# A recommender tower: layer 1 from one float32 product to three float32r passes, with a moved schedule

## The edit

Layer 1's four float32 products become three float32r passes each. For that `w0` is kept as a high and a low part. VectorE writes a product into a PSUM bank (`z_bank`, in the place of `x_bank`), ScalarE copies its float32r high part out, VectorE subtracts to get the low part, and only then is the next product written to that bank. The base of x goes into layer 1's own bank, between the sum of one tile and the first pass of the next. The steps of the side work move: two of the four products of tile t+2 stand late in tile t, the rest early in the tile that follows. Layer 1's passes stand at steps 6 to 10. The second half of a block's transposes uses a `d_bank` instead of layer 1's bank.

```diff
-BASE_AT, Z_AT, SQUARE_AT, STACK_AT = 0, (1, 2, 4, 5), (6, 7), 9
-X_AT, P_AT, P_LO_AT, SUM1_AT, SUM2_AT, KEEP_AT = 5, 10, 11, 12, 13, 14
-L1_AT = (0, 1, 0, 1, 0, 1, 0, 1, 1)
+P_AT, P_LO_AT, SUM1_AT, BASE_AT = 10, 10, 11, 12
+Z_AHEAD_AT, Z_AT = (13, 15), (1, 3)
+SPLIT_AHEAD_AT, SPLIT_AT = (14,), (0, 2, 4)
+SQUARE_AT, STACK_AT, X_AT, SUM2_AT, KEEP_AT = (5, 6), 7, 8, 9, 14
+FOLD1_AT, FOLD2_AT = (5, 6), (10, 12)
+L1_AT = (0, 0, 0, 0, 0, 0, 3, 3, 3, 3, 1)
...
-        z = sb("z", [P, 2, CHUNKS, C])
+        z_hi = sb("z_hi", [P, CHUNKS, C], F32R)
+        z_lo = sb("z_lo", [P, CHUNKS, C], F32R)
...
-        x_bank = ctx.enter_context(nc.psum_tensor("x_bank", [P, C], F32))
-
-        turn_banks = (a_bank[2][:, :, :].rearrange(flat), l1_bank[:, :])
+        z_bank = ctx.enter_context(nc.psum_tensor("z_bank", [P, C], F32))
+
+        turn_banks = (a_bank[2][:, :, :].rearrange(flat), d_bank[2][:, :, :].rearrange(flat))
...
                 act.wait_ge(loaded[par], 80 * (u + 1))
-                wait(act, stack_ready, t)
-                nc.scalar.activation(x_bank[:, :], xb[:, par, 0, :], ACT.Copy).then_inc(base_in_psum, 1)
+                wait(act, sum1_added, t)
+                nc.scalar.activation(l1_bank[:, :], xb[:, par, 0, :], ACT.Copy).then_inc(base_in_psum, 1)
+
+            def high_part(t, k):
+
+                act.wait_ge(z_ready, CHUNKS * t + k + 1)
+                nc.scalar.activation(z_hi[:, k, :], z_bank[:, :], ACT.Copy).then_inc(z_hi_ready, 1)
...
                 if k == 0:
                     dve.wait_ge(base_in_psum, t + 1)
-                    wait(dve, l1_done, t - 1)
-                nc.vector.tensor_tensor(z[:, par, k, :], x_bank[:, :], xb[:, par, k + 1, :],
+                    wait(dve, stack_ready, t)
+                else:
+                    dve.wait_ge(z_lo_ready, CHUNKS * t + k)
+                nc.vector.tensor_tensor(z_bank[:, :], l1_bank[:, :], xb[:, par, k + 1, :],
                                         ALU.mult).then_inc(z_ready, 1)
 
+            def products_low(t, k):
+
+                dve.wait_ge(z_hi_ready, CHUNKS * t + k + 1)
+                nc.vector.tensor_tensor(z_lo[:, k, :], z_bank[:, :], z_hi[:, k, :].bitcast(F32),
+                                        ALU.subtract).then_inc(z_lo_ready, 1)
...
-            def layer1(t, k, par, b_turned):
-
-                if k == 0:
-                    pe.wait_ge(turned_out, 2 * (b_turned + 1))
-                    wait(pe, sum1_added, t)
+            def layer1(t, n, par):
+
+                k, part = n // 3, n % 3
+                if n == 0:
+                    pe.wait_ge(z_ready, CHUNKS * (t + 1))
                 if k < CHUNKS:
-                    pe.wait_ge(z_ready, CHUNKS * t + k + 1)
-                    nc.tensor.matmul(l1_bank[:, :], w0[:, k, :], z[:, par, k, :], start=k == 0, stop=False)
+                    pe.wait_ge(z_lo_ready, CHUNKS * t + k + 1)
+                    w, m = ((w0h, z_hi), (w0l, z_hi), (w0h, z_lo))[part]
+                    nc.tensor.matmul(l1_bank[:, :], w[:, k, :], m[:, k, :], start=n == 0, stop=False)
```

More of the change, by code:

```diff
@@ L72, in build_cin_tower @@
         w1l = sb("w1l", [P, F, N], F32R)
-        w0 = sb("w0", [P, CHUNKS, N])
+        w0h = sb("w0h", [P, CHUNKS, N], F32R)
+        w0l = sb("w0l", [P, CHUNKS, N], F32R)
         w0_stack = sb("w0_stack", [3 * F, N], F32R)
@@ L115, in build_cin_tower @@
         mixed_flat = mixed[:, :, :].rearrange(flat)
-        w0_flat = w0[:, :, :].rearrange(flat)
-        w0b = mixed_flat[:, 0:CHUNKS * N]
-        w0c = mixed_flat[0:F, CHUNKS * N:CHUNKS * N + N]
+        w0 = mixed_flat[:, 0:CHUNKS * N]
+        w0b = mixed_flat[:, CHUNKS * N:2 * CHUNKS * N]
+        w0c = mixed_flat[0:F, 2 * CHUNKS * N:2 * CHUNKS * N + N]
         h1 = scaled[:, :, :].rearrange(flat).rearrange("p (c b) -> p c b", b=B)
@@ L149, in build_cin_tower @@
         ids_moved = sem("ids_moved")
+        w0_summed = sem("w0_summed")
         w0_hi_ready = sem("w0_hi_ready")
@@ L159, in build_cin_tower @@
         z_ready = sem("z_ready")
+        z_hi_ready = sem("z_hi_ready")
+        z_lo_ready = sem("z_lo_ready")
         squared = sem("squared")
@@ L225, in _ @@
             sp.dma_start(ids_all[:, :, :], ids.rearrange("(t p) f -> p t f", p=P)).then_inc(ids_in, 16)
-            sp.dma_start(w0_flat, w0_pairs.rearrange("p k n -> p (k n)")).then_inc(w0_in, 16)
+            sp.dma_start(w0, w0_pairs.rearrange("p k n -> p (k n)")).then_inc(w0_in, 16)
             sp.dma_start(w0b, w0_swapped.rearrange("p k n -> p (k n)")).then_inc(w0_in, 16)
@@ L362, in _ @@
         def _(act):
-            act.wait_ge(w0_in, 48)
+            act.wait_ge(w0_summed, 1)
+            nc.scalar.activation(w0h[:, :, :].rearrange(flat), w0, ACT.Copy)
             for q in range(2):
@@ L402, in base @@
                 act.wait_ge(loaded[par], 80 * (u + 1))
-                wait(act, stack_ready, t)
-                nc.scalar.activation(x_bank[:, :], xb[:, par, 0, :], ACT.Copy).then_inc(base_in_psum, 1)
+                wait(act, sum1_added, t)
[3 more added lines that the diff above has]
+                nc.scalar.activation(z_hi[:, k, :], z_bank[:, :], ACT.Copy).then_inc(z_hi_ready, 1)
             def square(t, step, par):
                 if step == 0:
-                    act.wait_ge(z_ready, CHUNKS * (t + 1))
-                    nc.scalar.activation(x_bank[F:2 * F, :], xb[F:2 * F, par, 0, :], ACT.Square).then_inc(squared, 1)
+                    act.wait_ge(z_lo_ready, CHUNKS * (t + 1))
+                    nc.scalar.activation(z_bank[F:2 * F, :], xb[F:2 * F, par, 0, :], ACT.Square).then_inc(squared, 1)
                 else:
-                    wait(act, l1_done, t - 1)
                     nc.scalar.activation(z_stack[:, par, :], xb[0:3 * F, par, 0, :], ACT.Square).then_inc(squared, 1)
@@ L428, in tile @@
                         base(t + 2, u + 1, par)
+                    if there(t + 2) and at in SPLIT_AHEAD_AT:
+                        high_part(t + 2, SPLIT_AHEAD_AT.index(at))
+                    if there(t + 1) and at in SPLIT_AT:
+                        high_part(t + 1, len(SPLIT_AHEAD_AT) + SPLIT_AT.index(at))
                     if there(t + 1) and at == X_AT:
                         copy_x(t + 1, 1 - par)
-                    if there(t + 2) and at in SQUARE_AT:
-                        square(t + 2, SQUARE_AT.index(at), par)
+                    if there(t + 1) and at in SQUARE_AT:
+                        square(t + 1, SQUARE_AT.index(at), 1 - par)
                     if there(t + 1) and at == P_AT:
@@ L478, in _ @@
             base(0, 0, 0)
+            for k in range(CHUNKS):
+                high_part(0, k)
             for step in range(SQUARES):
                 square(0, step, 0)
+            layer1_out(0, 0)
             base(1, 0, 1)
-            layer1_out(0, 0)
-            for step in range(SQUARES):
-                square(1, step, 1)
+            for k in range(len(SPLIT_AHEAD_AT)):
+                high_part(1, k)
             act.wait_ge(w1_ready, 1)
@@ L520, in _ @@
             most, rest = slice(0, (CHUNKS - 1) * N), slice((CHUNKS - 1) * N, CHUNKS * N)
-            nc.vector.tensor_tensor(w0_flat[:, most], w0_flat[:, most], w0b[:, most], ALU.add)
+            nc.vector.tensor_tensor(w0[:, most], w0[:, most], w0b[:, most], ALU.add)
             for q in range(3):
                 rows = slice(F * q, F * (q + 1))
-                nc.vector.tensor_tensor(w0_flat[rows, rest], w0_flat[rows, rest], w0b[rows, rest], ALU.add)
+                last = nc.vector.tensor_tensor(w0[rows, rest], w0[rows, rest], w0b[rows, rest], ALU.add)
+            last.then_inc(w0_summed, 1)
             dve.wait_ge(w0_hi_ready, 1)
+            nc.vector.tensor_tensor(w0l[:, :, :].rearrange(flat), w0, w0h[:, :, :].rearrange(flat).bitcast(F32),
+                                    ALU.subtract)
             nc.vector.tensor_tensor(w0_stack[2 * F:3 * F, :], w0c, w0_stack[0:F, :].bitcast(F32),
@@ L539, in products @@
                     dve.wait_ge(base_in_psum, t + 1)
-                    wait(dve, l1_done, t - 1)
-                nc.vector.tensor_tensor(z[:, par, k, :], x_bank[:, :], xb[:, par, k + 1, :],
+                    wait(dve, stack_ready, t)
+                else:
+                    dve.wait_ge(z_lo_ready, CHUNKS * t + k)
+                nc.vector.tensor_tensor(z_bank[:, :], l1_bank[:, :], xb[:, par, k + 1, :],
                                         ALU.mult).then_inc(z_ready, 1)
+            def products_low(t, k):
+                dve.wait_ge(z_hi_ready, CHUNKS * t + k + 1)
+                nc.vector.tensor_tensor(z_lo[:, k, :], z_bank[:, :], z_hi[:, k, :].bitcast(F32),
+                                        ALU.subtract).then_inc(z_lo_ready, 1)
             def stack_low(t, par):
                 dve.wait_ge(squared, SQUARES * (t + 1))
-                nc.vector.tensor_tensor(z_stack[F:2 * F, par, :], x_bank[F:2 * F, :],
```

(37 more changed lines are left out.)

## The program it belongs to

```python
def _cin_forward(inputs, filters):        # inputs: b x 32 x 32
    x0 = prev = inputs
    outs = []
    for W in filters:                     # two layers, 128 features each
        z = jnp.einsum('bhd,bmd->bhmd', x0, prev)
        b, h, m, d = z.shape
        z = z.reshape(b, h * m, d)
        cur = jax.nn.relu(jnp.einsum('bpd,pn->bnd', z, W[0]))
        prev = cur
        outs.append(cur)
    return jnp.sum(jnp.concatenate(outs, axis=1), axis=-1)
...
h = jnp.concatenate([z, dense_ctx], axis=1)
h = jnp.maximum(h @ W_top1 + b_top1, 0.0)
h = jnp.maximum(h @ W_top2 + b_top2, 0.0)
y = h @ W_top3
```

## The kernel as it stood

| what | value |
| --- | --- |
| time, median of 3 runs | 1850.54 us (1849.88 to 1851.49) |
| profiled execution: its own time, its span | 1849.7 us, 1847.9 us |
| TensorE matmul busy | 1724.1 us, 93% |
| VectorE busy | 1458.4 us, 79% |
| ScalarE busy | 1360.8 us, 74% |
| GpSimd busy | 1486.9 us, 80% |
| chain that ended last, by engine | TensorE 67%, VectorE 11%, issue 8%, GpSimd 7%, ScalarE 3%, DMA 2% |

### One profiled run, no edit

How to read it: one execution, slowest core, us unless ns; L and a number is a source line. 1 busy time by engine, 2 the same in 40 slices (tenths; PEclk the granted TensorE clock), 3 DMA queues, 4 the chain that set the end, 5 groups by cost and what they waited for, 6 DMA issues and landing times.

```text
span 1847.9 us, 32969 instructions
## 1 busy us (share of the span) xinstructions
PE 1724.1 (93%) x6904; PEld 1292.0 (70%) x6904; DVE 1458.4 (79%) x4673; ACT 1360.8 (74%) x4479; POOL 1486.9 (80%) x1166
## 2 busy tenths in 40 slices
PE   0299999999999999999999999999999999999998
PEld 0177777777767777677767777677776777777775
DVE  1178888888878888888878888788887888888885
ACT  1168877887768777787768777787777877778784
POOL 7657899889887998878987898878987777777773
PEclk9999999999999999999999999999999999999999
DMA  2312111211111121121111111111211211111100
GB/s 71 99 73 75 46 47 60 73 49 47 58 50 60 57 60 49 43 75 52 46 54 64 51 52 60 45 63 60 60 45 48 73 43 44 57 58 51 32 1 0
DMA packets 68204, 99.29 MB, mean 54 GB/s; under 512 B 8642, under 2 KB 25570, under 8 KB 68099
## 3 DMA queue, kind: packets, MB, share of 16 engines
q1 hardware_dynamic: 59906, 94.11, 14.5%
q0 software_dynamic: 8192, 4.21, 2.6%
HBM read 92.00 MB, written 6.30 MB: 53 GB/s over the span
## 4 chain that ended last, share of the span: by engine, by line
PE 67%; DVE 11%; issue 8%; POOL 7%; ACT 3%; DMA 2%; SPq 1%; DVEq 1%; ACTq 0%; POOLq 0%
PE l_bank L719 10%; PE d_bank L731 10%; PE d_bank L732 9%; PE d_bank L733 9%; PE a_bank L733 9%; PE a_bank L731 9%; PE a_bank L732 9%; DVE mixed L615 9%; POOL pair L308 3%; POOL landing L300 3%; ACT scaled L423 2%; DMA xb<-x_rows 2%; POOL a_sum L308 1%; DVE sum L586 1%; PE l_bank L722 1%
## 5 line engine op out<-in xcount | busy, mean ns | idle before, releaser
L423 ACT ACTIVATE scaled<-a_bank,x_now 128x128 f32<-128x128 f32 x4096 | 1170.6, 373 | 373.5 <-PE a_bank L733 334.6
L615 DVE SCALAR_TENSOR_TENSOR mixed<-d_bank,x_now,scaled 128x128 f32<-128x128 f32 x4096 | 1136.6, 344 | 288.0 <-ACT scaled L423 267.8
L308 POOL TENSOR_TENSOR pair<-mixed 128x512 f32<-128x512 f32 x512 | 664.7, 1308 | 244.3 <-DVE mixed L615 231.4
L731 PE MATMUL a_bank<-w1h,p_hi 128*128 128x512 f32 x1024 | 507.9, 496 | 12.7 <-DVE p_lo L553 9.8
L731 PE MATMUL d_bank<-w1h,p_hi 128*128 128x512 f32 x1024 | 409.2, 400 | 31.2 <-DVE mixed L615 31.0
L733 PE MATMUL d_bank<-w1h,p_lo 128*128 128x512 f32 x1024 | 405.6, 396 | 0.0
L732 PE MATMUL d_bank<-w1l,p_hi 128*128 128x512 f32 x1024 | 405.2, 396 | 0.0
L733 PE MATMUL a_bank<-w1h,p_lo 128*128 128x512 f32 x1024 | 403.9, 394 | 0.0
L732 PE MATMUL a_bank<-w1l,p_hi 128*128 128x512 f32 x1024 | 403.3, 394 | 0.0
L308 POOL TENSOR_TENSOR a_sum<-pair 128x512 f32<-128x512 f32 x256 | 333.2, 1301 | 20.1
L300 POOL DMA_INDIRECT landing<-in_tbl,ids_now x256 | 250.3, 978 | 54.2 <-issue 35.9
(11 more groups left out here) (85 smaller groups left out, 581.1 us busy)
## 6 DMA issues: line engine op xcount, KB each, us to landing
xb<-x_rows SPq DMA_DIRECT2D x320, 256.0 KB
landing<-in_tbl,ids_now POOLq DMA_INDIRECT x256
x_rows<-x_t SPq DMA_DIRECT2D x32, 128.0 KB, 2.4
x_rows<-x_t SPq DMA_DIRECT2D x32, 64.0 KB, 3.6
landing<-in_wt SPq DMA_DIRECT2D x1, 512.0 KB, 6.6
e_ring<-in_wt SPq DMA_DIRECT2D x1, 512.0 KB, 11.5
w<-in_w_pairs SPq DMA_DIRECT2D x1, 256.0 KB, 3.2
mixed<-in_w_swapped SPq DMA_DIRECT2D x1, 256.0 KB, 2.9
```

The source lines that it names most:

```text
L308: nc.gpsimd.tensor_tensor(out_, in0, in1, ALU.add).then_inc(pool_summed, 1)
L423: last = nc.scalar.activation(scaled[:, at % (2 * HALF), h * N:(h + 1) * N], a_bank[bank(par, at, A_BANKS)[0]][:, h, :], ACT.Copy, scale=x ...
L615: last = nc.vector.scalar_tensor_tensor(out=mixed[:, slot, cols], in0=d_bank[bank(par, at, D_BANKS)[0]][:, h, :], scalar=x_now[:, par, j, ...
L731: nc.tensor.matmul(o, p_hi[:, par, cols], hi, start=True, stop=False)
```

## Forecast, written ahead of the run

VectorE was to become the limit at 25.5 us a tile, just above TensorE; 0.44 us saved per tile, 28 us over 64 tiles, less 8 us for stalls and start, gave 1830 us, range 1800 to 1868.

## Timing with the edit

Run time went up by 3.4%.

The changed kernel took 1913.09 us (median of four runs, 1912.03 to 1913.66) against 1850.49 us: 1.0337 times, 95% interval 1.0319 to 1.0355. It is 62.6 us slower. The profiled execution took 1912.03 us.

The account below looks back on a forecast made before the run.

Parts of the forecast that it names:

- The gain on TensorE: Layer 1's four float32 products as three float32r passes each: 0.68 us less per tile, a TensorE floor of 25.26 us.
- The added load: Four ScalarE copies of about 0.62 us and four VectorE subtractions of about 0.68 us per tile; VectorE at 25.5 us.
- the three PSUM banks and the steps that carry layer 1 should absorb most of it: Claim that most of the 3.6 us serial turn between VectorE and ScalarE would be absorbed.
- the turn through the product bank: Product, high part, scaling, mixing and low part in series on VectorE and ScalarE: 3.6 us against 2.8 us for two TensorE steps.
- The stalls at the turn of a block and the start: Stalls near the turn of eight-tile blocks stay with less slack, and the serial start lengthens: 8 us taken off the gain.
- The other side: Turns through the product bank not absorbed: 26.4 us a tile, 1880 us; chance of a slower kernel 0.28.
- The tile of before: Time between two ends of layer 1 in an undisturbed tile before the change, paced by TensorE: 25.94 us.

Follow-up runs that it names:

- run 38: Not a run label but a count: 38 of 256 subtractions, in the changed kernel with four SBUF buffers at the old steps, 2077.60 us.

## Afterwards

### Why the prediction was wrong

The forecast was 1830 us (1800 to 1868), 20 us faster; measured were 1913.09 us, 62.6 us slower. The main cause is the serial turn between two engines that work their lists in order: VectorE makes a product into the one product bank, ScalarE must copy its high part before it may scale for the next step, and VectorE must wait for that scaling before it mixes and makes the next product. A turn takes 3.50 us for two steps that TensorE does in about 2.8 us, and for which VectorE's own work, without the waits, takes 3.26 us. With all the added work kept but these waits taken out the kernel took 1845.98 us, 67 us less than the changed one; with the waits kept and VectorE's four subtractions per tile taken out it took 1924.46 us, and a tile lasted 27.17 us, as long as with them (27.08 us). Before the change four tiles in a row took 26.33 us each: 64 times the difference of 0.75 us is 48 of the 62.6 us.

- **The gain on TensorE was right, and a little small.** Three float32r passes for a float32 product were put at 0.68 us less per tile, 44 us in all. With the passes alone, without the split, the kernel took 1801.09 us, 50.9 us less than before.
- **The added load was seen, but mis-sized, and it works in another way.** VectorE was forecast to become the limit at 25.5 us a tile, which left 28 us of gain, a loss of about 16 us. With the same work and no waits the kernel gained 4.9 us in place of the 50.9 us, so the load took about 46 us. VectorE did not become the limit in that run: TensorE held 81% of the chain and VectorE 8%, and a tile took 26.56 us with VectorE busy for 1605.9 / 64 = 25.1 us. But around the products VectorE falls behind TensorE (3.26 us for two steps against 2.8), and TensorE's weight loads waited 125.0 us in all for the mixing, against 61.1 us with the passes alone. That split from the waits is approximate: in the run without the waits the copy read SBUF (702 ns for 601), the squares stood one step later, and what ScalarE's copies cost was not measured apart from the subtractions. The load alone thus uses up most of the gain, but does not make the kernel slower.
- **The step that failed: "the three PSUM banks and the steps that carry layer 1 should absorb most of it".** The sentence speaks of the turn through the product bank. The turn was foreseen at 3.6 us and measured at 3.50 us; that it would be absorbed was assumed, and the sum has no term for it. Spare banks let TensorE run ahead; they do not shorten a circle. In the changed kernel the circle closes over the tile: three turns of 3.50 us lead to the last product, and from there squares, mixing, the sum of layer 1, the base and a scaling lead on, through the same two engines, to the first product of the next tile, 16.58 us later. The chain over the tile shown holds no piece of TensorE (ScalarE waits 1.1 us a tile for TensorE there, off the chain), so what TensorE saved could not be used. The waits that had been put at nothing came out at about 67 us.
- **The stalls at the turn of a block and the start were put at 8 us, too little.** Beside the 48 us of the longer tiles, about 15 of the 62.6 us are left for them: a block grew by 8.5 us, of which eight longer tiles make 6.0 us. The waits have a part in that too, for without them a block took 216.17 us, less than the 217.15 us of before.
- **The other side was named, and too cheap.** The strongest case against was the turns not being absorbed, at 26.4 us a tile and 1880 us. That is the mechanism that the runs show; it needed the sum around the whole circle, 27.08 us. The tile of before was also taken from one undisturbed tile, 25.94 us; with the 26.33 us of four in a row, 26.4 us would have meant hardly any loss.

What is left open: whether the one bank makes the turn, or the place of the high part right behind its product in ScalarE's list; the runs with four SBUF buffers, meant to tell, were spoiled by slower subtractions. Nor were the squares, which stood one step later in the run without the waits, moved by themselves. Open, too, is how much of the 16.58 us belongs to the link from layer 1's sum to the base that now shares its bank. ScalarE waits 60.3 us there in all. Moving base, products and squares one step later took that wait away but made layer 1 wait 128 us for the last product, and the kernel took 1951.39 us. That run, the one with four buffers and later high parts (1973.46 us) and a first form of the run without the waits (1927.14 us) would by their times alone speak for the load; each opened a new cost that its trace shows, but only the last was run again without it (1845.98 us).

### What to carry to other kernels

When a change makes two in-order engines hand one buffer to and fro, follow the hand-over around until it meets itself and add up that circle, before adding up busy times: here no engine but TensorE was over 85% busy and the kernel still slowed by 3.4%. Add up each engine's own work along the same stretch as well: the circle's 3.50 us stood only 0.24 us above VectorE's 3.26 us. A consumer placed right behind its producer's step in the other engine's list makes that engine wait for the producer's whole lag, here 0.83 us each time. An experiment that removes a wait must be searched for the wait it adds: two of the seven here had opened a new one, ahead of layer 1.

### What the runs showed of the hardware

A VectorE subtraction of two SBUF tensors got far longer beside GpSimd's work: 1,462 ns on average against 682 ns with one operand in PSUM, same shape. The timeline of the run with four SBUF buffers at the old steps, VectorE and GpSimd:

```profile
911.33 0.68 DVE L572 TENSOR_TENSOR z_lo<-z,z_hi 128x512 fp32r<-128x512 f32 x1
...
914.75 1.28 POOL L317 TENSOR_TENSOR a_sum<-pair 128x512 f32<-128x512 f32 x1
914.84 1.74 DVE L572 TENSOR_TENSOR z_lo<-z,z_hi 128x512 fp32r<-128x512 f32 x1
...
917.44 2.41 POOL L317 TENSOR_TENSOR a_fold<-a_sum 128x1024 f32<-128x1024 f32 x1
...
919.18 1.24 DVE L572 TENSOR_TENSOR z_lo<-z,z_hi 128x512 fp32r<-128x512 f32 x1
```

The subtraction at 911.33 has next to no GpSimd addition beside it (one ends at 911.42, the next begins at 913.37) and takes 0.68 us. The one at 914.84 begins while GpSimd adds (914.75 to 916.03) and ends 0.55 us after it; the one at 919.18 begins in an addition that ends at 919.85 and ends 0.57 us after it. In the whole run 38 of the 256 subtractions meet no addition of GpSimd and take 671 to 694 ns; the other 218 take 1,599 ns on average. So it is not the two SBUF operands by themselves that make it long. The Trainium skill says in "SBUF — State Buffer", section "Who interferes with whom", that a VectorE instruction with two SBUF inputs contends with a GpSimd instruction that reads SBUF, and one with a single SBUF input does not; the trace agrees, with 1,462 ns against 677 ns for the product that reads PSUM in the same run. With it a product bank in PSUM, for all its turn, is cheaper here than four buffers in SBUF: 1913.09 us against 2077.60 us at the same steps, where the subtractions alone keep VectorE busy for 374.3 us in place of 174.7 us.
